# Counting the special edges of a graph layer: four full rounds, a fifth packed into one row, and an open loop of 16 columns

### Which function is being tuned?

```python
src = jnp.concatenate([edge_index[0], loops])      # an index past M - 1 reads the last node
dst = jnp.concatenate([edge_index[1], loops])      # an index past M - 1 adds to nothing
e = leaky_relu(a_src[src] + a_dst[dst], 0.2)
ee = jnp.exp(e - segment_max(e, dst)[dst])
denom = segment_sum(ee, dst)
alpha = ee / (denom[dst] + 1e-16)
agg = segment_sum(h[src] * alpha[:, :, None], dst) + b_gat
scores = _layernorm(agg, ln_gamma, ln_beta).reshape(M, HEADS, NUM_EXPERTS).mean(1)
topk_s, topk_i = jax.lax.top_k(scores, 2)
w = softmax(topk_s)
for ei in range(4):
    out += g_ei[..., None] * (gelu(x @ W1[ei] + b1[ei]) @ W2[ei] + b2[ei])
```

### Which lines change?

`ROUNDS0` falls from 6 to 4 and `ROUNDS1` from 3 to 2. A fifth round pulls its eights into a row `late` of 256 columns and makes no one-hots; six passes over that row pack its largest 48 values, which are counted in chunks of 32 and 16. The open loop then takes, in each pass, eight values from `late` and eight from the whole of `key`, and counts 16 columns. Its count comes from two sums over the segments of a partition. The quarters of experts are placed anew.

```diff
-ROUNDS0 = 6
-ROUNDS1 = 3
+ROUNDS0 = 4
+ROUNDS1 = 2
+LATE = 1
+PASSES = 6
+LATE_CHUNKS = (32, 16)
+CHUNKS0 = ROUNDS0 * (RC // 32)
+CHUNKS1 = CHUNKS0 + len(LATE_CHUNKS)
-PRE_ROUND = 8
-PRE_LISTS = 27
+PRE_ROUND = 11
+PRE_LISTS = 33
+PRE_LATE = 10
-IN_SCAN = 68
-IN_EXCHANGE = 86
-IN_MERGE = 98
+IN_SCAN = 62
+IN_EXCHANGE = 72
+IN_MERGE = 94
...
+            late = sb("late", [P, LATE * RC])
...
-            pre(PRE_ROUND)
+            pre(PRE_LATE)
+            for k, width in enumerate(LATE_CHUNKS):
+                chunk(CHUNKS0 + k, width, CHUNKS0 + k + 1)
             pe.wait_ge(s_round, 1)
-            n = pe.value_load(n_round[0:1, 0:1], min_val=1, max_val=SEG // 8)
+            n = pe.value_load(n_round[0:1, 0:1], min_val=1, max_val=EC // 8)
             with pe.Fori(0, n) as i:
-                histogram(lambda q: i * (RC // HIST) + (ROUNDS0 * (RC // HIST) + q + 1))
+                chunk(0, 16, i + (CHUNKS1 + 1))
...
-            then(dve.tensor_reduce(tot[:, 1:2], segs[:, :], AX.X, ALU.max))
+            then(dve.tensor_scalar(fa[:, 0:EC // SEG], segs[:, :], -8.0 * (ROUNDS0 + LATE), 0.0, ALU.add, ALU.max))
+            then(dve.tensor_reduce(tot[:, 1:2], fa[:, 0:EC // SEG], AX.X, ALU.add))
+            then(dve.tensor_scalar(fa[:, 0:EC // SEG], segs[:, :], -8.0 * ROUNDS0, 0.0, ALU.add, ALU.max))
+            then(dve.tensor_scalar(fa[:, 0:EC // SEG], fa[:, 0:EC // SEG], 8.0 * LATE, None, ALU.min))
+            then(dve.tensor_reduce(tot[:, 2:3], fa[:, 0:EC // SEG], AX.X, ALU.add))
...
+            def eight(at, of):
+                then(dve.max(cand[:, at:at + 8], of))
+                return dve.match_replace(of, cand[:, at:at + 8], of, 0.0)
...
-            then(dve.tensor_scalar(ia[:, 0:1], top2[:, 1:2], 7.0 - 8.0 * ROUNDS0, 8.0, ALU.add, ALU.max))
+            then(dve.tensor_scalar(t1[:, :], top2[:, 2:3], -8.0 * PASSES, top2[:, 1:2], ALU.add, ALU.max))
+            then(dve.tensor_scalar(ia[:, 0:1], t1[:, :], 7.0, 8.0, ALU.add, ALU.max))
...
+            for r in range(LATE):
+                eights_of_key(late[:, RC * r:RC * r + RC])
+            for k in range(PASSES):
+                then(eight(8 * k, late[:, :]))
+            digits(8 * PASSES)
+            for k, width in enumerate(LATE_CHUNKS):
+                dve.wait_ge(s_hist, CHUNKS0 + k - 1)
+                hots(CHUNKS0 + k, sum(LATE_CHUNKS[:k]), width)
...
             with dve.Fori(0, n) as i:
                 steps[0] = 0
-                round_of_eights(lambda q: dve.wait_ge(s_hist, i * EACH + (ROUNDS0 * EACH + q - 1)))
+                eight(0, late[:, :])
+                then(eight(8, key[:, :]))
+                digits(16)
+                dve.wait_ge(s_hist, i + CHUNKS1)
+                hots(0, 0, 16)
                 dve.sem_clear(s_vec)
```

More of the change, by code:

```diff
@@ L722, in ffn_layer @@
         none = sb("none", [1, ROWW])
-        tot = sb("tot", [P, 2])
-        top2 = sb("top2", [P, 2])
+        tot = sb("tot", [P, 3])
+        top2 = sb("top2", [P, 3])
         n_own, n_all, f1, f2 = (sb(k, [P, 1]) for k in ("n_own", "n_all", "f1", "f2"))
@@ L1170, in _, with chunk @@
                 heads(b)
+            def chunk(q, width, one_at):
+                pe.wait_ge(s_one, one_at)
+                for j in range(width):
+                    ins = pe.matmul(hist, one_lo[:, q % 2, j, :], one_hi[:, q % 2, j, :], start=False, stop=False,
+                                    skip_group_check=True)
+                ins.then_inc(s_hist, 1)
             def histogram(s_at):
                 for q in range(RC // HIST):
[L1174 to L1178, removed]
+                    chunk(q, HIST, s_at(q))
             pre(PRE_LISTS)
@@ L1335, in _ @@
             pre(PRE_UNIT)
-            for r in range(ROUNDS0 + 1):
+            for r in range(ROUNDS0):
                 pre(PRE_ROUND)
+            pre(PRE_LATE)
             pre(6)
@@ L1456, in _, with hot, hots, eights_of_key @@
             then(dve.tensor_reduce(tot[:, 0:1], lsegs[:, :], AX.X, ALU.max))
-            then(dve.tensor_reduce(tot[:, 1:2], segs[:, :], AX.X, ALU.max))
-            dve.nop().then_inc(s_tot, 1)
[L1460 to L1467, removed]
+            then(dve.tensor_scalar(fa[:, 0:EC // SEG], segs[:, :], -8.0 * (ROUNDS0 + LATE), 0.0, ALU.add, ALU.max))
[3 more added lines that the diff above has]
+            then(dve.tensor_reduce(tot[:, 2:3], fa[:, 0:EC // SEG], AX.X, ALU.add))
+            dve.nop().then_inc(s_tot, 1)
+            def hot(into, digit, q, n, first, width):
+                cols = slice(first, first + width)
+                return dve.tensor_tensor(into[:, q % 2, 0:width, :].rearrange("p j (a b) -> p j a b", b=2),
+                                         iota[:, 0:n].rearrange("p (a b) -> p a b", b=2).unsqueeze(1).to_broadcast([P, width, n // 2, 2]),
+                                         digit[:, cols, :].unsqueeze(2).to_broadcast([P, width, n // 2, 2]), ALU.is_equal)
+            def hots(q, first, width):
+                hot(one_lo, lo, q, P, first, width)
+                hot(one_hi, hi, q, NT, first, width).then_inc(s_one, 1)
+            def eights_of_key(into):
                 for q in range(EC // SEG):
-                    ins = dve.max(cand[:, 8 * q:8 * q + 8], key[:, SEG * q:SEG * q + SEG])
+                    ins = dve.max(into[:, 8 * q:8 * q + 8], key[:, SEG * q:SEG * q + SEG])
                 then(ins)
@@ L1472, in round_of_eights, with digits @@
                     part_of = key[:, SEG * q:SEG * q + SEG]
-                    ins = dve.match_replace(part_of, cand[:, 8 * q:8 * q + 8], part_of, 0.0)
+                    ins = dve.match_replace(part_of, into[:, 8 * q:8 * q + 8], part_of, 0.0)
                 then(ins)
[L1475 to L1484, removed]
+            def eight(at, of):
+                then(dve.max(cand[:, at:at + 8], of))
+                return dve.match_replace(of, cand[:, at:at + 8], of, 0.0)
+            def digits(n):
+                then(dve.tensor_scalar(ia[:, 0:n], cand[:, 0:n], -1.0, None, ALU.add))
+                then(dve.tensor_scalar(ib[:, 0:n], ia[:, 0:n], P - 1, None, ALU.bitwise_and))
+                dve.tensor_copy(lo[:, 0:n, :], ib[:, 0:n].unsqueeze(2).to_broadcast([P, n, 2]))
+                then(dve.tensor_scalar(ic[:, 0:n], ia[:, 0:n], 7, None, ALU.arith_shift_right))
+                then(dve.tensor_copy(hi[:, 0:n, :], ic[:, 0:n].unsqueeze(2).to_broadcast([P, n, 2])))
             EACH = RC // HIST
@@ L1604, in rounds @@
                 for r in range(begin, end):
-                    def before(q):
+                    eights_of_key(cand)
+                    digits(RC)
+                    for q in range(EACH):
                         if r * EACH + q >= 2:
                             dve.wait_ge(s_hist, r * EACH + q - 1)
-                    round_of_eights(before)
+                        hots(q, HIST * q, HIST)
             rounds(0, ROUNDS1)
@@ L1617, in _ @@
             rounds(ROUNDS1, ROUNDS0)
-            then(dve.tensor_scalar(ia[:, 0:1], top2[:, 1:2], 7.0 - 8.0 * ROUNDS0, 8.0, ALU.add, ALU.max))
+            then(dve.tensor_scalar(t1[:, :], top2[:, 2:3], -8.0 * PASSES, top2[:, 1:2], ALU.add, ALU.max))
+            then(dve.tensor_scalar(ia[:, 0:1], t1[:, :], 7.0, 8.0, ALU.add, ALU.max))
             then(dve.tensor_scalar(n_round[:, 0:1], ia[:, 0:1], 3, None, ALU.logical_shift_right))
             dve.nop().then_inc(s_round, 1)
-            n = dve.value_load(n_round[0:1, 0:1], min_val=1, max_val=SEG // 8)
+            for r in range(LATE):
[6 more added lines that the diff above has]
+                hots(CHUNKS0 + k, sum(LATE_CHUNKS[:k]), width)
+            n = dve.value_load(n_round[0:1, 0:1], min_val=1, max_val=EC // 8)
             restart()
```

### Where does the old version spend its time?

One profiled execution on the slowest core, in us unless ns is written; L12 is line 12 of the kernel. 1 busy time (PEld: TensorE's weight loads), 2 busy tenths in 40 slices (PEclk: granted clock), 3 DMA queues, 4 the chain that ended last, 5 costly groups with the idle time before them and its releaser, 6 DMA issues. The chain is left out here.

```text
span 4473.9 us, 57648 instructions
## 1 busy us (share of the span) xinstructions
PE 3700.8 (83%) x20244; PEld 2126.7 (48%) x20244; DVE 3186.4 (71%) x6154; ACT 1468.9 (33%) x2017; POOL 1195.3 (27%) x1134
## 2 busy tenths in 40 slices
PE   5999999999956868887999864775878878999957
PEld 2333333333324645555666533564545555666634
DVE  3676666667659889989871276859898989890257
ACT  2555555455523411121334311213421212333321
POOL 0111111111100017520373621000007820175430
PEclk9999999999976989788999987786889878999978
DMA  3000000000024200000123266125300000123247
GB/s 133 10 29 20 11 29 29 20 11 29 20 103 151 76 26 20 25 31 24 42 57 51 72 235 247 57 80 181 107 30 20 28 23 24 36 57 58 62 160 281
DMA packets 157205, 302.59 MB, mean 68 GB/s; under 512 B 32132, under 2 KB 115460, under 8 KB 151812
## 3 DMA queue, kind: packets, MB, share of 16 engines
q1 hardware_dynamic: 98244, 181.17, 11.2%
q10 hardware_dynamic: 25920, 94.38, 5.7%
q0 software_dynamic: 32768, 23.36, 3.5%
HBM read 183.47 MB, written 115.35 MB: 67 GB/s over the span
## 5 line engine op out<-in xcount | busy, mean ns | idle before, releaser
L1113 PE MATMUL l_pu<-l_tt,l_w 128*128 128x512 f32 x2048 | 1026.4, 627 | 123.6 <-ACT l_hid L1271 69.1
L1124 PE MATMUL l_pd<-l_w,l_hid 128*128 128x256 f32 x4096 | 972.8, 381 | 3.0 <-ACT l_hid L1271 3.0
L1124 PEld LDWEIGHTS l_pd<-l_w,l_hid 128*128 128x128 f32 x4096 | 787.6, 192 | 331.3 <-issue 248.5
L1271 ACT ACTIVATE l_hid<-l_pu,l_b 128x512 f32<-128x512 f32 x512 | 349.5, 686 | 1336.7 <-PE l_pu L1113 1330.6
L370 DVE TENSOR_TENSOR at_pr<-at_ps,at_decay 128x1024 f32<-128x1024 f32 x512 | 604.0, 1218 | 199.7 <-PE at_ps L491 198.5
L298 ACT ACTIVATE at_ab<-at_pr 128x1024 f32<-128x1024 f32 x512 | 537.1, 1055 | 525.3 <-DVE at_pr L370 505.6
L1113 PEld LDWEIGHTS l_pu<-l_tt,l_w 128*128 128x128 f32 x2048 | 407.4, 202 | 434.8 <-issue 408.5
L1053 POOL DMA_INDIRECT l_g<-hs_rows,l_i_src x336 | 317.2, 944 | 545.9 <-DVE l_i_src L1677 444.1
L998 POOL DMA_INDIRECT slots<-l_list,l_to x288 | 348.6, 1210 | 238.6 <-DVE l_to L1573 151.5
L491 PE MATMUL at_ps<-at_qr,at_kr 32*128 32x512 f32 x2048 | 318.0, 642 | 22.9 <-DVE at_pr L370 11.8
L1176 PE MATMUL l_ph<-l_one_hi,l_one_lo 128*128 128x64 bf16 x3584 | 191.3, 230 | 156.2 <-DVE l_one_hi L1463 156.2
(11 more groups left out here) (322 smaller groups left out, 4307.9 us busy)
## 6 DMA issues: line engine op xcount, KB each, us to landing
ys<-l_yst ACTq DMA_DIRECT2D x112, 512.0 KB, 2.7
l_yb<-ys SPq DMA_DIRECT2D x28, 2048.0 KB, 10.0
l_tt<-tT ACTq DMA_DIRECT2D x36, 512.0 KB, 3.3
at_xt<-in_x SPq DMA_DIRECT2D x16, 1024.0 KB, 5.4
l_xt<-x SPq DMA_DIRECT2D x32, 512.0 KB, 4.0
tT<-l_xnT ACTq DMA_DIRECT2D x32, 512.0 KB, 4.2
l_xo<-x SPq DMA_DIRECT2D x28, 512.0 KB, 4.3
x<-at_xt SPq DMA_DIRECT2D x8, 1024.0 KB, 4.3
```

Of the source, the lines that this page charges most:

```text
L1113: ins = pe.matmul(ps_u[q % 2][:, :], w1[:, e, c, P * q:P * q + P], tt[:, s, c, :], start=(c == 0), stop=(c == KK - 1))
L1124: ins = pe.matmul(out, hid[:, k % 2, c, P * r:P * r + P], w2[:, k % GE, c, :], start=False, stop=(c == MB - 1), skip_group_check=True)
L1271: act.activation(hid[:, k % 2, q, :], ps_u[q % 2][:, :], ACT.Gelu, bias=b1[:, k % GE, q:q + 1]).then_inc(s_act, 1)
```

### How fast was the old version?

| | before |
|---|---|
| median of 3 runs | 4475.72 us |
| the profiled execution's own time | 4475.74 us |
| its span in the profile | 4473.9 us |
| TensorE matmul busy | 3700.8 us (83%) |
| VectorE busy | 3186.4 us (71%) |
| ScalarE busy | 1468.9 us (33%) |
| GpSimd busy | 1195.3 us (27%) |
| one-hots `one_lo`, both layers | 112 instructions, 256.4 us |
| match-replaces of `key`, both layers | 448 instructions, 176.8 us |
| histogram matmuls, both layers | 3584, 191.3 us |

### What did the forecast say?

VectorE was taken to bound the rounds of special edges. Each layer gains 99 - 37 + 15 = 77 us, both 154 us; less a little for a second open-loop pass, that gave 4325 us, range 4285 to 4372.

### Faster or slower?

Faster: a run takes 3.8% less time than it did.

| | before | after |
|---|---|---|
| median of 8 runs each | 4475.51 us | 4305.45 us |
| ratio, 95% interval | | 0.962 (0.9609 to 0.9630) |
| span of the profiled execution | 4473.9 us | 4309.3 us |
| VectorE busy | 3186.4 us | 3031.8 us |
| TensorE matmul busy | 3700.8 us | 3620.3 us |

What follows compares the result with a forecast made beforehand.

Steps and rivals of the forecast that it cites:

- 99 us saved in the rounds: Each layer, fifth round's start to the final count: 158.9 us removed, 60 us put in their place, so 99 us saved.
- 37 us given back to TensorE's quarters there: Rounds of each layer: 11 quarters delay the first histogram chunk, VectorE waits for its buffer, four rounds lose 37 us.
- 15 us gained behind the final count: Window loop of each layer: it ends only when all quarters are done, 119 instead of 123; 15 us taken.
- a second pass of the open loop: Open loop in one layer: the data may ask for another pass, 20 us; a little taken off the gain for it.
- 60 us from the start of the fifth round to the count: Each layer: late round 24 us, six passes 6, digits and chunks 6, one open-loop pass 18 with 5 around.
- six passes over 256 columns: Passes after the late round: 6 us, from 0.33 and 0.40 us for each 256 columns.
- TensorE reaches its first chunk about 10 us late: Each round: 11 quarters at 3.44 us delay the first histogram chunk by 10 us; with two buffers VectorE waits.
- 7, 10, 10 and 10: VectorE's losses in us in the four rounds of a layer, waiting for the first chunk's buffer; 37 in all.

### Why was the prediction right, and which of its terms were off?

The kernel went from 4475.5 to 4305.5 us. The forecast was 4325 us, from 99 us saved in the rounds, 37 us given back to TensorE's quarters there and 15 us gained behind the final count, 77 us in each layer, less a little for a second pass of the open loop.

- **What the removed rounds save was right, as a sum with one pass.** The forecast was 60 us from the start of the fifth round to the count instead of 158.9. The trace has 78.9 us with two passes of 21.1 us; less one pass that is 57.8. One term was added up wrongly and came out right: six passes over 256 columns at the 0.33 and 0.40 us that were given for each make 4.4 us, not the 6 us of the sum, and the trace has 5.9.
- **The second pass was taken too lightly.** It was allowed for in one layer and came in both. With the loop held to one pass the kernel took 4263.7 us, so the two second passes cost 42 us.
- **Eleven quarters in a round delay VectorE, by 30.8 us in a layer and not 37.** The forecast was that TensorE reaches its first chunk about 10 us late and VectorE waits for one of two buffers. The trace has eight such waits with 63.0 us in sum over both layers, in the second 7.82, 10.60, 3.13 and 9.70 us; the forecast was 7, 10, 10 and 10, so the mis-sized one is the third, behind a unit of the lists. With eight quarters put back in a round the waits are gone and the count comes 30.8 us sooner.
- **The step that failed was the term of 15 us behind the count.** It said that the window loop ends only when all quarters are done, with 119 steps instead of 123 behind the count. The last quarter did come 14.9 us sooner behind the count (405.8 us instead of 420.7). But before the change it did not end the loop: the quarters were done at 4269.0 us and the loop ended at 4293.6, 24.6 us later. What ended it was GpSimd, whose 64 gathers and 24 scatters start behind the exponential and ran one behind the other up to 4291.1 us. With the new places the exponential came 35.6 us earlier behind the count, GpSimd was done (404.2 us behind the count) just ahead of the quarters, and the loop ended 2.2 us behind the last quarter. So the loop's end came 37.4 us earlier behind the count and not 15: the 14.9 us of the quarters and the 24.6 us by which GpSimd had outlasted them, less the 2.2 us. A sum with 3.44 us for each of the 123 steps hides this, as it puts the last quarter about 20 us too late and so near the loop's end (an estimate: behind the count twelve steps are only half a quarter, as the first four steps of a stage have only the up half and the last four only the down half, 12 times 1.72 us).
- **The terms together.** In a layer: 80.0 us less from the fifth round to the count, 30.8 us more in the rounds, about 2 us more before them (226.1 instead of 224.3 us from the scan's end to the first round), 37 us less behind the count. That makes 84 us, for both 168 us; the two profiled executions differ by 164.6 us and the medians by 170. The second pass (21 us in a layer) and the missed 22 us behind the count nearly cancelled. That the total came closer than its terms was luck.

**The main cause of the outcome** is twofold. The final count comes 47.7 us earlier in each layer, as VectorE has less to do in the rounds, although it now waits for TensorE there. And the window loop ends 37.4 us sooner behind the count, as 81 steps of quarters instead of 91 stand between the count and the exponential that GpSimd's gathers and scatters wait for (268.0 us instead of 303.6), so that GpSimd no longer outlasts TensorE's quarters. Neither half gives the gain alone. With the new rounds and the old counts of quarters the kernel took 4427.0 us, 47 us less than before: the count came 78.5 us earlier in each layer, but 55.1 us of it went back to quarters that no longer fit ahead of it. With the new places and the old rounds it took 4406.1 us, 67 us less. Together the two halves give 170, which is 56 more than the sum. Part of the 56 is that only the changed kernel has 11 quarters in a round: they cost 30.8 us there and save 41.4 us behind the count, and with eight in a round the kernel took 4327.3 us, 22 us more. The rest was not run by itself; two more quarters in the late round (3.44 us each in both layers, an estimated 14 us) and the input of the exponential, which cut the places' gain to 36.0 us of 41 in the old rounds (10 us for both), would make up most of it. With only the three places in the window loop put back the changed kernel took 4353.2 us, 48 us more.

What the runs leave open is the size of these last two parts by themselves, and which of the open loop's two sums asked for the second pass.

### What carries over to other kernels?

Where an engine works through filler in a fixed order, work removed from another engine is worth only what the filler lets through: count the filler steps between the last result and the next thing that waits for it, and move them with the change. Ask what ends a stage before taking a gain there, by the idle time just behind the last filler (28.43 us here said that TensorE wasn't the one; 6.57 us after the change, that it nearly or wholly was), and count half steps as halves. When two lines of work end a stage together, as here after the change, a further gain needs both: by the rows, bringing only the exponential forward again would leave the quarters, which already end the loop. An open loop with a count from the data is to be priced for the count that the data give; here one more pass was 21 us on the path in each layer.

### What did the runs show of the hardware?

The maximum of eight and the match-replace over 8192 columns took 8.68 us each, where 32 of them over 256 columns took 10.5 and 12.7 us: 17.4 us instead of 23.2 for the same columns. One alone over 256 columns was recorded with 0.43 and 0.41 us. The Trainium skill ("VectorE: DVE Perf Modes", section on the TRN2 errata) says that a VectorE instruction that reads SBUF pays a fixed cost whatever its size and that a single large tile pays it once. By its table, 58 cycles and one for each element at 0.96 GHz, a maximum over 8192 columns would be an estimated 8.59 us. This trace agrees within about 1%, with 8.68 us recorded.

TensorE's clock moved within a round. The windows view before gives a mean granted clock of 0.94 for the stretch with eight quarters and of 0.57 for the histogram's, in which it had fallen to 0.50, the lower of its two levels (1.2 GHz), from 3535 on (columns: stretch, its length, busy us and instructions of TensorE, its weight loads, VectorE, ScalarE and GpSimd, then the clock):

```profile
3498.00:3530.00 32.00, 31.57 (x160) 21.41 (x160) 31.79 (x106) 10.29 (x16) 25.30 (x23) 0.94 0.16 50
3530.00:3550.00 20.00, 10.55 (x192) 9.64 (x192) 20.00 (x13) 0.00 (x0) 18.17 (x6) 0.57 0.02 3
3535.00:3550.00 15.00, 7.79 (x133) 7.00 (x130) 15.00 (x11) 0.00 (x0) 13.48 (x5) 0.50 0.01 2
```

In the third of these stretches TensorE idled 1.45 us before each chunk; a chunk took 1.89 us there against 1.11 us right behind the quarters. In the kernel before, these slower chunks held up nothing, as VectorE made a chunk only every 3.34 us and idled 0.7 us in all ahead of its one-hots. A round that followed another directly also began its quarters slowly: in the second round after, the first four matmuls took 3.72 us instead of 1.88. In the changed kernel these quarters stand ahead of the chunk that VectorE waited 10.60 us for, so an estimated 1.8 us of that wait, the difference of the two, goes to the clock; no run was made without it.
